# The gather of field 13 in the last chunk, row by row from SyncE

## The edit

For chunk 7 GpSimd leaves out the gather of field 13. SyncE loads the 128 row numbers into the tile `row_ids_sb`, reads them into registers in twelve lots (18 rows after the first x0 transfers, then 7 and 10 after each x0 transfer, then 25), and starts one transfer a row, of 17 floats: the row and one float behind it, which falls on the first column of field 14. GpSimd issues the gather of field 14 in chunk 7, its last gather, when all 128 rows have landed. `take_window` for group 3 of chunk 7 waits for the rows also.

```diff
@@ -33,6 +33,9 @@
 EPAD = Q + 2 * R
 GA = 3
 XS = 3
+ROW_FIELD = 13
+ROW_CHUNK = B // P - 1
+ROW_LOTS = (18, 7, 10, 7, 10, 7, 10, 7, 10, 7, 10, 25)
 
 LP = 125
 LMAX = 10
...
@@ -106,6 +109,7 @@
             return ctx.enter_context(nc.semaphore(name))
 
         ids_sb = sb("ids_sb", [P, T, S], I32)
+        row_ids_sb = sb("row_ids_sb", [1, P], I32)
         ids_small_sb = sb("ids_small_sb", [P, T, NS], I32)
         ident = sb("ident", [P, P])
         alpha3_sb = sb("alpha3_sb", [P, 3, G, 2, W])
@@ -206,6 +210,8 @@
         y_done = sem("y_done")
         y_ready = sem("y_ready")
         s_out = sem("s_out")
+        s_row_ids = sem("s_row_ids")
+        s_rows = sem("s_rows")
 
         def flat(bank):
             return bank.rearrange("p a b -> p (a b)")
@@ -245,6 +251,20 @@
                 sp.dma_start(x_rep[:, t % XS, gs.start:gs.stop].rearrange("p g c b -> p (g c b)"),
                              (x0a if gs.start == 0 else x0b)[t]).then_inc(landed[t % XS], 16)
 
+            def fetch_rows(lot):
+
+                first = sum(ROW_LOTS[:lot])
+                assert sum(ROW_LOTS) == P and len(ROW_LOTS) == 2 * (T - XS) + 2
+                _, rows = nc.values_load_multi_w_load_instructions(
+                    row_ids_sb[0:1, first:first + ROW_LOTS[lot]], engines=[mybir.EngineType.SP], min_val=0,
+                    max_val=row_table.shape[0] // D - 2,
+                    skip_runtime_bounds_check_because="every id is a row of its table, as for the other gathers")
+                for n, row in enumerate(rows):
+                    at = ROW_FIELD * D
+                    sp.dma_start(e_sb[first + n:first + n + 1, ROW_CHUNK, at:at + D + 1],
+                                 row_table[bass.DynSlice(row * D, D + 1)].unsqueeze(0)).then_inc(s_rows, 16)
+
+            sp.dma_start(row_ids_sb[:], row_ids).then_inc(s_row_ids, 16)
             sp.dma_start(alpha3_sb[:, :, 1:G], alpha3[:, :, 1:G]).then_inc(s_alpha[1], 16)
             load_x0(0, range(GA), s_xa)
             load_x0(0, range(GA, G), s_xb)
@@ -260,11 +280,17 @@
             for t in range(2, XS):
                 load_x0(t, range(GA), s_xa)
                 load_x0(t, range(GA, G), s_xb)
+            sp.wait_ge(s_row_ids, 16)
+            sp.wait_ge(e_pad, 1)
+            fetch_rows(0)
             for t in range(XS, T):
                 sp.wait_ge(x_ready, AT_STEP[t - XS, GA - 1] + 1)
                 load_x0(t, range(GA), s_xa)
+                fetch_rows(2 * (t - XS) + 1)
                 sp.wait_ge(x_ready, AT_STEP[t - XS, G - 1] + 1)
                 load_x0(t, range(GA, G), s_xb)
+                fetch_rows(2 * (t - XS) + 2)
+            fetch_rows(len(ROW_LOTS) - 1)
             sp.wait_ge(y_ready, 1)
             sp.dma_start(out.rearrange("(p t) o -> p (t o)", t=T), y_sb[:]).then_inc(s_out, 16)
             sp.wait_ge(s_out, 16)
@@ -278,6 +304,10 @@
                 if t >= 2:
                     pool.wait_ge(s_e[g][t % 2], 16 * len(gathered(g)) * (t // 2))
                 for f in gathered(g):
+                    if (t, f) == (ROW_CHUNK, ROW_FIELD):
+                        continue
+                    if (t, f) == (ROW_CHUNK, ROW_FIELD + 1):
+                        pool.wait_ge(s_rows, 16 * P)
                     pool.indirect_dma_start(e_sb[:, t, f * D:(f + 1) * D], None, tables[f],
                                             bass.IndirectOffsetOnAxis(ids_sb[:, t, f:f + 1], 0))\
                         .then_inc(s_e[g][t % 2], 16)
@@ -718,7 +748,10 @@
 
             def take_window(t, g):
 
-                act.wait_ge(s_e[g][t % 2], 16 * len(gathered(g)) * (t // 2 + 1))
+                by_rows = t == ROW_CHUNK and ROW_FIELD in gathered(g)
+                act.wait_ge(s_e[g][t % 2], 16 * (len(gathered(g)) * (t // 2 + 1) - by_rows))
+                if by_rows:
+                    act.wait_ge(s_rows, 16 * P)
                 act.wait_ge(e_taken, 2 * (2 * t + parts_needed(g)))
                 if t >= 2:
                     act.wait_ge(win_done, AT_STEP[t - 2, g] + 1)
@@ -840,6 +873,9 @@
     x0_rows = np.broadcast_to(x0_rows, (T, HI, R, G, HP * P)).reshape(T, P, G, HP * P)
     x0a = give("r_x0_a", x0_rows[:, :, 0:GA].reshape(T, P, GA * HP * P))
     x0b = give("r_x0_b", x0_rows[:, :, GA:G].reshape(T, P, (G - GA) * HP * P))
+    row_ids = give("row_ids", np.asarray(inputs["ids"])[:, ROW_FIELD].reshape(P, T)[:, ROW_CHUNK].reshape(1, P))
+    row_table = np.asarray(inputs[f"tbl_{ROW_FIELD}"]).reshape(-1)
+    row_table = give("row_table", np.concatenate([row_table, np.zeros(D, np.float32)]))
     w_top1_z = give("w_top1_z", w_top1[0:K * H].reshape(K, H, N1).transpose(1, 0, 2).reshape(K * H, N1))
     w_top1_d = give("w_top1_d", w_top1[K * H:])
     w_top2 = give("w_top2", inputs["W_top2"])
```

More of the change, by code:

```diff
@@ L70, in small_tables, with tower @@
     return [(f, n // LP) for f, n in enumerate(rows) if n % LP == 0 and n <= LP * LMAX]
-def tower(nc, ids, small_ids, small_rows, tables, tab_small, x0a, x0b, w_top1_z, w_top1_d, w_top2, b_top2, w_top3,
+def tower(nc, ids, small_ids, small_rows, tables, tab_small, x0a, x0b, row_ids, row_table, w_top1_z, w_top1_d, w_top2, b_top2, w_top3,
           dense_t, params, alpha3, pick, identity, small, out):
@@ L887 @@
     out = nc.dram_tensor("out_y", (B, 1), F32, kind="ExternalOutput").ap()
-    tower(nc, ids, small_ids, small_rows, tables, tab_small, x0a, x0b, w_top1_z, w_top1_d, w_top2, b_top2, w_top3,
+    tower(nc, ids, small_ids, small_rows, tables, tab_small, x0a, x0b, row_ids, row_table, w_top1_z, w_top1_d, w_top2, b_top2, w_top3,
           dense_t, params, alpha3, pick, identity, small, out)
```

## What the kernel has to compute

```python
# B=1024 samples, S=16 embedding fields, F=39 fields of x0, D=16, K=16
e = stack([tbl_f[ids[:, f]] for f in range(16)], axis=1)            # (B, 16, 16)
A = repeat(x0, s, axis=1)                                           # (B, 624, 16)
Bm = repeat(e, f, axis=2).reshape(b, s * f, d)                      # (B, 624, 16)
z = einsum('bnh,bnd,nk,khd,kd->bkh', A, Bm, alpha, w, hv[..., 0])   # (B, 16, 16)
h = concatenate([z.reshape(B, 256), dense_ctx], axis=1)
h = maximum(h @ W_top1 + b_top1, 0)                                 # 272 -> 512
h = maximum(h @ W_top2 + b_top2, 0)                                 # 512 -> 256
y = h @ W_top3                                                      # (B, 1)
```

## Baseline

| | before |
|---|---|
| time, median of 3 | 205.12 us (202.79 to 205.31) |
| the profiled execution's own time | 203.33 us |
| its span | 201.5 us |
| TensorE matmuls busy | 112.7 us (56%) x1311 |
| VectorE busy | 84.0 us (42%) x117 |
| ScalarE busy | 37.8 us (19%) x114 |
| GpSimd busy | 77.6 us (39%) x85 |
| the 80 gathers (line 281) | 77.2 us, 965 ns each |
| chain that ended last, "another core or an unknown queue" | 48% |
| chain that ended last, TensorE | 38% |

### Its profile

How to read it: one execution, slowest core, us unless ns; L and a number is a source line. 1 busy time by engine, 2 the same in 40 slices (tenths; PEclk the granted TensorE clock), 3 DMA queues, 4 the chain that set the end, 5 groups by cost and what they waited for, 6 DMA issues and landing times.

```text
span 201.5 us, 3165 instructions
## 1 busy us (share of the span) xinstructions
PE 112.7 (56%) x1311; PEld 85.5 (42%) x1311; DVE 84.0 (42%) x117; ACT 37.8 (19%) x114; POOL 77.6 (39%) x85
## 2 busy tenths in 40 slices
PE   7958733100000004111101369999999999999995
PEld 3847411000000002000000147878787878788764
DVE  5593230000000000200000079989899999882452
ACT  2343000000000101000000042463342323224310
POOL 3787777777777777777750000000000000000000
PEclk9999999999999999999999999999999999999999
DMA  5999998000000000000000029686868581000000
GB/s 128 352 397 393 222 396 293 9 8 7 7 7 7 7 7 7 7 7 7 7 7 0 0 68 385 214 329 225 321 205 311 176 310 80 3 3 0 3 0 1
DMA packets 7885, 24.74 MB, mean 123 GB/s; under 512 B 2512, under 2 KB 4992, under 8 KB 5824
## 3 DMA queue, kind: packets, MB, share of 16 engines
q1 hardware_dynamic: 4896, 23.35, 32.8%
q0 software_dynamic: 2560, 0.66, 3.2%
q10 hardware_dynamic: 416, 0.54, 0.9%
HBM read 24.54 MB, written 0.00 MB: 122 GB/s over the span
## 4 chain that ended last, share of the span: by engine, by line
another core or an unknown queue 48%; PE 38%; DVE 6%; DMA 3%; issue 2%; SPq 1%; ACT 1%; ACTq 0%; DVEq 0%
PE zp L345 11%; PE hp L382 7%; PE hp L408 7%; PE win L339 5%; PE lk L317 4%; DMA alpha_sb<-in_alpha 3%; PE hp L377 2%; DVE e_sb L599 1%; PE hp L445 1%; DVE chosen L588 1%; DVE x_sb L614 1%; DVE onehot L545 1%; DVE tab L562 1%; PE zp L408 0%
## 5 line engine op out<-in xcount | busy, mean ns | idle before, releaser
L281 POOL DMA_INDIRECT e_sb<-in_tbl,ids_sb x80 | 77.2, 965 | 26.3 <-issue 24.1
L614 DVE TENSOR_TENSOR x_sb<-x_rep,win 128x1024 f32<-128x1024 f32 (+1 forms) x41 | 48.2, 1191 | 68.9 <-remote 58.8
L345 PE MATMUL zp<-x_sb,coef 128*32 128x128 f32 x600 | 29.6, 291 | 25.6 <-issue 25.4
L339 PE MATMUL win<-ident,e_both 128*128 128x128 f32 x40 | 13.8, 346 | 41.7 <-issue 39.8
L345 PEld LDWEIGHTS zp<-x_sb,coef 128*32 128x32 f32 x600 | 15.8, 113 | 31.9 <-issue 27.5
L339 PEld LDWEIGHTS win<-ident,e_both 128*128 128x128 f32 x40 | 5.8, 145 | 50.9 <-issue 47.1
L588 DVE SCALAR_TENSOR_TENSOR chosen<-apart_sq,lk 128x416 f32<-128x416 f32 (+1 forms) x16 | 9.7, 604 | 37.5 <-remote 36.2
L327 PE MATMUL hp<-wbd,alpha_sb 128*64 128x128 f32 x80 | 14.9, 419 | 15.3 <-issue 15.1
L327 PEld LDWEIGHTS hp<-wbd,alpha_sb 128*64 128x64 f32 x80 | 9.5, 212 | 19.9 <-issue 19.8
L382 PE MATMUL hp<-z_sb,w_sb 128*128 128x128 f32 x128 | 16.9, 277 | 0.0
L408 PE MATMUL hp<-h_sb,w_sb 128*128 128x128 f32 x120 | 16.4, 279 | 0.1
(11 more groups left out here) (45 smaller groups left out, 63.0 us busy)
## 6 DMA issues: line engine op xcount, KB each, us to landing
x_rep<-in_r_x_a SPq DMA_DIRECT2D x8, 1536.0 KB
x_rep<-in_r_x_b SPq DMA_DIRECT2D x8, 1024.0 KB
e_sb<-in_tbl,ids_sb POOLq DMA_INDIRECT x80
alpha_sb<-in_alpha SPq DMA_DIRECT2D x1, 768.0 KB
w_sb<-in_w_top_z SPq DMA_DIRECT2D x1, 512.0 KB
w_sb<-in_w_top SPq DMA_DIRECT2D x1, 512.0 KB
x_sb<-in_tab_small ACTq DMA_DIRECT2D x1, 432.0 KB
alpha_sb<-in_alpha SPq DMA_DIRECT2D x1, 192.0 KB
```

The costliest lines, as they stand in the source:

```text
L281: pool.indirect_dma_start(e_sb[:, t, f * D:(f + 1) * D], None, tables[f], bass.IndirectOffsetOnAxis(ids_sb[:, t, f:f + 1], 0))\
L339: nc.tensor.transpose(win[k % 3][:, 0, :], e_both[:, t % 2, g].rearrange("p h i r -> p (h i r)"), ident[:]).then_inc(win_done, 1)
L345: last = nc.tensor.matmul(z_part(t, zh)[32 * c:32 * c + 32], coef[:, g, 4 * zh + c, :, :].rearrange("p h k -> p (h k)"), x_sb[:, AT_STEP[t ...
L614: nc.vector.tensor_tensor(x_sb[:, k % G, pairs.start:pairs.stop, :], x_rep[:, t % XS, g, pairs.start:pairs.stop, :], win[k % 3][:, 0, :].u ...
```

## Expected

The prediction saw the opening paced by GpSimd's issue of gathers, not their data, and TensorE setting the pace from 116 us. Taking 1.5 us off 205.1, with SyncE's rows costing nothing, gave 203.6 us, range 200.8 to 208.0.

## On the chip

Change in run time: +3.0%.

| | before | after |
|---|---|---|
| median of 10 runs each | 206.61 us (202.79 to 208.73) | 210.94 us (208.27 to 211.27) |
| ratio of the compared runs | | 1.0298 (95% interval 1.0227 to 1.037) |
| the profiled execution's own time | 203.33 us | 209.79 us |
| its span | 201.5 us | 208.0 us |
| GpSimd busy | 77.6 us x85 | 75.8 us x84 |

The kernel is slower, by 2.1% by the medians and by 3.0% by the ratio, and outside the forecast range of 200.8 to 208.0 us. The ratio compares fast runs only, which for the kernel before are the four of its ten up to 205.31 us. The lines that answer to those of before follow. First the chain of waits of the kernel after (start us, us, what), from the last load of row numbers on.

The account below looks back on a forecast made before the run.

Parts of the forecast that it names:

- the case that the late gather or the small transfers slow TensorE: Milder slower outcome: TensorE slowed as the early gathers seem to, 208 to 212 us; slower by over 2% had chance 0.18.
- The last x0 issue came at 162.4; 25 rows more end near 177.5: End of SyncE's queue: rows landed at 180, late gather about 183, some 7 us before ScalarE's last windows at 190.7.
- The prediction's own prices: SyncE's issue costs: 0.33 us for a steady issue, 0.6 estimated for a row with loading and computing an address.
- the landing and the late gather: After SyncE's last row near 177.5 us: rows landed at 180, the late gather about 183.
- its slower case: SyncE at 1.0 us a row: 110 rows from 118.7 end at 229, kernel about 244 us; over 2% slower had 0.18.
- the likely one: Rows on SyncE at 0.6 us end in time, TensorE sets the end, 203.6 us; within 2% had chance 0.74.
- The estimate of 0.6 us a row: SyncE's row issue with loading and computing an address; lots of 7 and 10 take 4.2 and 6.0 us.
- TensorE's slow stretch ends a fixed time after GpSimd's last gather: Opening, before 116 us: two issues fewer, 2.5 us, take up to 2.5 us off, counted as 1.5; otherwise nothing.
- The 35.1 us for which the prediction has VectorE stand still: Opening, until 116.0 us: second of VectorE's two standstills, after one of 53.7 us, charged to no engine of this core.

## Looking back

### Why the prediction was wrong

Forecast were 203.6 us, 1.5 us less than before, with SyncE's rows ending well before anything wants them. Measured were 210.94 us, where the kernel before took 206.61. The forecast had named 208 to 212 us for the case that the late gather or the small transfers slow TensorE. The time fell there by luck: neither of them slowed it.

**The main cause.** SyncE's queue of rows ends too late. Its last row is issued at 192.6 us and lands at 193.8; the window of step (7, 3) waits for it. GpSimd's gather of field 14 waits for it too and lands at 196.9, and the last window, whose copy ended at 191.2 before the change, is copied then. TensorE has little to do in between (1.5 us busy of the 6 from 191 to 197), and finishes at a lower granted clock. With the same 128 transfers, but the last 25 of them issued ahead of the main stretch, the kernel took 203.76 us, against 207.41 for the kernel before measured beside it (ratio 0.9861). With 10 rows more behind the last x0 transfer than in the change as made it took 217.25 us, and with 10 fewer 205.43 (ratios 1.0513 and 0.989).

**The step that failed.** "The last x0 issue came at 162.4; 25 rows more end near 177.5" puts the end of the rows 15 us too early, in two places. First, the lot of 10 that follows the last x0 transfer was forgotten: 35 rows stand behind it, not 25, which is 6.2 us at 0.62 us a row. Second, the last x0 transfer was left where it stood before. A chunk's 17 rows and two x0 transfers keep SyncE for 11.6 us, while it used to send a chunk's x0 every 9.9 us, so SyncE falls behind by 1.7 us a chunk; the last x0 transfer is issued at 170.1 us, 7.7 us later. The remaining 1.2 us are waits and loads of a few tenths. The question to ask was not whether each lot fits into its gap, but what the whole queue adds up to: 110 rows at 0.62 us and ten x0 transfers at 0.38 us from 118.7 us on are 72 us, which end at 190.7. The prediction's own prices were enough to see it: 17 rows at 0.6 and two transfers at 0.33 ask 10.9 us of a chunk's 9.9, and 110 rows at 0.6 alone end at 184.7, not at 177.5; with the ten transfers it is 188.0, and 5.5 us more, which the prediction gave the landing and the late gather, miss the 190.7. That is the sum that the prediction made for its slower case, with 1.0 us a row, and not for the likely one.

**What held.** The estimate of 0.6 us a row was right behind 118 us: 0.21 us to load a number and 0.41 to issue. During the opening, while GpSimd issued its gathers, a row cost 3.7 us, which did no harm, as SyncE had nothing else to do. The x0 transfers were early enough even when 7.7 us late: from VectorE's step (0, 3), the first behind the slow opening, to the end the kernel with the 25 rows in front takes 82.0 us, the kernel before 81.9. The stretch of GpSimd's gathers was the right place to look for a gain: with the two last gathers simply left out the kernel is 1.1% faster (ratio 0.9894, interval 0.9821 to 0.9966), near the 2.5 us that two issues of 1.25 us make. That TensorE's slow stretch ends a fixed time after GpSimd's last gather fits the traces in which TensorE had work at that moment: its usual pace came back 12.4 to 13.2 us behind the start of that gather (12.4 before, 12.7 after). But in this pair of traces it gained nothing. TensorE was at its pace 3.1 us earlier, at 112.8 us in place of 115.9, and step (0, 2) began at 117.47 us in both, as more of the opening's work was left to do. The 35.1 us for which the prediction has VectorE stand still are a piece of the chain of waits; VectorE itself was idle for 33.9. The small transfers didn't slow TensorE, which was busy 73.07 us of the 75 from 116 to 191 us, with 73.20 before.

**The account.** The spans of the two profiled executions differ by 6.5 us. 1.3 of them lie at the end of the opening, between VectorE's steps (0, 2) and (0, 3); with the two gathers left out and no row at all the gap there is as long as after the change (3.5 us), so the rows don't make it. From step (0, 3) to the end 5.2 us were lost. The last window's copy ended 76.3 us behind that step (197.20 - 120.94) in place of 71.6 (191.19 - 119.61), which is 4.7 us, and the work behind it took 10.8 us in place of 10.3. When the last window waited less long, in the kernel with 25 rows behind the last x0 transfer, TensorE stayed at its full level and that work took 9.3 us (203.8 - 194.46), so about 1.5 us of the 10.8 belong to the lower clock. The two medians differ by 4.3 us, less than the traces, as the profiled execution of the kernel before (203.33 us) is one of its shortest. The traces settle where time was lost behind the opening; they don't give the change of the opening, which scatters by several us from run to run.

**What stays open.** How much the gather's wait for the rows costs by itself rests on one pair of traces. With rows of 16 floats, which free the gather from waiting, the last window was copied 3.1 us earlier, counted from step (0, 2), with whose end SyncE's queue starts. Yet the kernel ended only 0.8 us earlier, because the work of two windows was left behind the last row, at the lower clock. So the late rows alone make most of the loss. Open too is what sets the length of the opening. In the three kernels with 78 gathers in GpSimd's run and no loss behind step (0, 3), the medians were 203.76 and 204.1 us against 207.41 with 80, and 205.43 against 206.92. With 79 gathers and 18 rows it was 207.08, which isn't half way, and no run here shows why.

### What to carry to other kernels

An engine that is idle for most of the time can still have a queue that is too long for its last deadline. Sum its whole queue from the moment it starts, with a price per item that includes the register loads, and compare the end of the sum with the moment when the last item is wanted; work that fits its gaps on paper pushes everything behind it by what it doesn't fit. Work without a dependence belongs at the front of such a queue: moving one line made the same 128 transfers a gain of 1.4% in place of a loss of 2 to 3%.

### What the runs showed of the hardware

Register instructions of SyncE ran some twenty times slower while GpSimd issued its gathers. The same three instructions a row, before 118 us and then behind it, in the kernel after:

```profile
L264 SPq FUSED_REGOPS  x18: 13/699/710, 20.6 to 84.8; - x18
L264 SPq MOVE e_sb<-in_row_table x18: 38/700/710, 20.7 to 86.2; - x18
L264 SPq DMA_DIRECT2D e_sb<-in_row_table x18: 5/700/1396, 20.8 to 87.5; - x18
```

```profile
L264 SPq FUSED_REGOPS  x110: 37/37/42, 120.8 to 192.5; - x110
L264 SPq MOVE e_sb<-in_row_table x110: 29/29/29, 120.9 to 192.6; - x110
```

A register operation that moves no data took 0.70 us (median) in the first stretch and 0.037 later, and 18 rows took 67.45 us, 3.7 us each in place of 0.41. TensorE shows the same grain: its matmuls stood 2.80 us apart, four times 0.70, as at 102.28 and 105.08 us in the kernel after:

```profile
102.28 0.37 PE L357 MATMUL hp<-wbd,alpha_sb 128*64 128x128 f32 x1 [2.43 <-issue]
105.08 0.37 PE L357 MATMUL hp<-wbd,alpha_sb 128*64 128x128 f32 x1 [2.43 <-issue]
```

GpSimd's last early gather there began at 100.07 us, and TensorE was back at its usual pace only at 112.8; before the change it was 103.51 and 115.9. First the kernel before, then the kernel after:

```profile
115.90 1.55 PE L327 MATMUL hp<-wbd,alpha_sb 128*64 128x128 f32 x11 [0.33 <-issue]
```

```profile
112.80 1.33 PE L357 MATMUL hp<-wbd,alpha_sb 128*64 128x128 f32 x9 [0.34 <-issue]
```

No run here shows by what the instructions are held. The two longest waits of the kernel before, 53.69 and 35.05 us, lie in this stretch and are 44% of its span. Two gathers fewer shortened the kernel by 1.1%. The slow stretch also means that a cost per instruction read from one stretch of a trace doesn't hold in another.

The granted clock behaved in two ways. It fell when TensorE had idled at the end, to 0.63 from 197 to 203 us in the kernel after. And through the whole slow opening, in which TensorE is mostly idle too, it stood at 1.00 in some executions and 0.50 in others (0.50 from 25 to 118 us with the 25 rows in front). The times of the two kinds overlap: of 13 runs of the kernel before, those with a mean clock of 0.99 to 1.00 took 205.6 to 208.4 us, those with 0.70 to 0.75 took 205.8 to 209.4.
